# Edge passes of a graph kernel: stores eight tiles behind the loads, seven message buffers, a shared broadcast buffer

## The diff under test

SyncE's store of a gelu tile comes eight steps behind the loads in place of six. The message ring has seven buffers in place of four, with a semaphore for each. The broadcast rows get no buffers of their own; they use seven of the 28 tiles of `x2`, which is written in the third pass only. The two scratch outputs of the third pass, whose values nobody reads, become single.

```diff
@@ -909,8 +909,7 @@
         rs_d = ring("rs_d", [P, ET])
         minus_d = ring("minus_d", [P, ET])
         shift_d = ring("shift_d", [P, ET])
-        dst_row = ring("dst_row", [P, 7, P])
-        msg = ring("msg", [P, RING, D])
+        msg = ring("msg", [P, 7, D])
         own = ring("own", [P, 7, D])
         tot = ring("tot", [P, 2, D])
         et_hi = ring("et_hi", [P, 2, KC, P], F32R)
@@ -918,13 +917,14 @@
         eo = ring("eo", [P, RING, D])
         xe = eo
         x2 = ring("x2", [P, U, D])
+        dst_row = x2[:, 14:21, 0:P]
         sum_e = ring("sum_e", [P, ET])
         minus_mean = ring("minus_mean", [P, ET])
         square_e = ring("square_e", [P, ET])
-        junk_a = ring("junk_a", [P, 2, D])
+        junk_a = ring("junk_a", [P, D])
         veps3 = ring("veps3", [P, ET])
         one_e = ring("one_e", [P, ET])
-        junk3 = ring("junk3", [P, 2, D])
+        junk3 = ring("junk3", [P, D])
 
         (e_pro, e_ready, same_done, carry_done, sum_done, tot_done, et_done, eh_done, el_done, pz_done, eo_done, x2e_done,
          mean3_done, sq3_done, eps3_done, pow3_done, sc3_done, dot3_done, fin3_done) = (sem(k) for k in (
@@ -932,8 +932,8 @@
             "pz_done", "eo_done", "x2e_done", "mean3_done", "sq3_done", "eps3_done", "pow3_done", "sc3_done", "dot3_done",
             "fin3_done"))
         e_var, powd_done, scd_done, on_done = (sem(k) for k in ("e_var", "powd_done", "scd_done", "on_done"))
-        M_LD, XE_LD, E_ST, OUT_ST = (sems(k) for k in ("m_ld", "xe_ld", "e_st", "oute_st"))
-        DR_LD, O_LD = sems("dr_ld", 7), sems("o_ld", 7)
+        XE_LD, E_ST, OUT_ST = (sems(k) for k in ("xe_ld", "e_st", "oute_st"))
+        DR_LD, O_LD, M_LD = sems("dr_ld", 7), sems("o_ld", 7), sems("m_ld", 7)
 
         pS, pE, pZ = bank[0:2], bank[2:4], bank[4:6]
         ext3 = [None] + [r[EXT:ROWS, :].rearrange("(t p) d -> t p d", p=P) for r in rows[1:]]
@@ -994,10 +994,10 @@
                 for layer in range(2):
                     for s in range(RING):
                         at_least(sp, E_ST[s], 16 * layer * ROUNDS)
-                    stages = [*([] if layer else [(load_row, 0)]), (load_own(layer), 0), (store_tile(layer), 6)]
+                    stages = [*([] if layer else [(load_row, 0)]), (load_own(layer), 0), (store_tile(layer), 8)]
                     plain(0, U, ET, stages, U)
                     turning(sp, U, ET, stages, U)
-                    plain(ET, ET + 6, ET, stages, U)
+                    plain(ET, ET + 8, ET, stages, U)
                 for s in range(RING):
                     sp.wait_ge(E_ST[s], 32 * ROUNDS)
                 last_visit(sp, [(load_own(2), 0), (load_x, 3), (store_edge, 22)], 22)
@@ -1010,10 +1010,10 @@
                 def fetch(layer, t):
 
                     n = layer * ET + t
-                    at_least(pool, sum_done, n - RING + 1)
+                    at_least(pool, sum_done, n - 6)
                     ids = src_i[:, t:t + 1] if layer == 0 else got_src[:, t, 1:2]
-                    g.indirect_dma_start(out=msg[:, t % RING, :], out_offset=None, in_=rows[layer],
-                                         in_offset=bass.IndirectOffsetOnAxis(ap=ids, axis=0)).then_inc(M_LD[t % RING], 16)
+                    g.indirect_dma_start(out=msg[:, t % 7, :], out_offset=None, in_=rows[layer],
+                                         in_offset=bass.IndirectOffsetOnAxis(ap=ids, axis=0)).then_inc(M_LD[t % 7], 16)
 
                 def power(c):
                     cols = slice(c * 4, c * 4 + 4)
@@ -1060,7 +1060,7 @@
                         n = total(layer, v)
                         at_least(pe, tot_done, n - 1)
                         pe.wait_ge(carry_done, n + 1)
-                        t_.matmul(pS[v.at(2)][:, 0:D], same[:, v.n, :], msg[:, v.at(RING), :], start=True,
+                        t_.matmul(pS[v.at(2)][:, 0:D], same[:, v.n, :], msg[:, v.at(7), :], start=True,
                                   stop=True).then_inc(sum_done, 1)
                     return stage
 
@@ -1115,9 +1115,9 @@
 
                 def spread_tile(v):
 
-                    alone(act, sq3_done, v.n - 1)
+                    alone(act, sq3_done, v.n)
                     alone(act, mean3_done, v.turn(4) + 1)
-                    nc.scalar.activation(junk_a[:, v.at(2), :], x2[:, v.at(U), :], ACT.Square,
+                    nc.scalar.activation(junk_a[:, :], x2[:, v.at(U), :], ACT.Square,
                                          bias=minus_mean[:, bass.ds(v.n, 1)],
                                          accum_out=square_e[:, bass.ds(v.n, 1)]).then_inc(sq3_done, 1)
 
@@ -1167,13 +1167,13 @@
                     def stage(v):
 
                         n = total(layer, v)
-                        dve.wait_ge(M_LD[v.at(RING)], 16 * (rounds(layer, v) + 1))
+                        dve.wait_ge(M_LD[v.at(7)], 16 * (v.turn(7) + layer * (ET // 7) + 1))
                         if isinstance(v.n, int) and v.n == 0:
                             v_.engine_nop().then_inc(carry_done, 1)
                             return
                         dve.wait_ge(sum_done, n)
-                        v_.scalar_tensor_tensor(out=msg[:, v.at(RING), :], in0=pS[(v.off - 1) % 2][:, 0:D],
-                                                scalar=carry_by[:, bass.ds(v.n, 1)], in1=msg[:, v.at(RING), :],
+                        v_.scalar_tensor_tensor(out=msg[:, v.at(7), :], in0=pS[(v.off - 1) % 2][:, 0:D],
+                                                scalar=carry_by[:, bass.ds(v.n, 1)], in1=msg[:, v.at(7), :],
                                                 op0=ALU.mult, op1=ALU.add).then_inc(carry_done, 1)
                     return stage
 
@@ -1233,9 +1233,9 @@
                                          ALU.add).then_inc(sc3_done, 1)
 
                 def route(v):
-                    at_least(dve, dot3_done, v.n - 1)
+                    at_least(dve, dot3_done, v.n)
                     alone(dve, mean3_done, v.turn(4) + 1)
-                    v_.scalar_tensor_tensor(out=junk3[:, v.at(2), :], in0=x2[:, v.at(U), :],
+                    v_.scalar_tensor_tensor(out=junk3[:, :], in0=x2[:, v.at(U), :],
                                             scalar=minus_mean[:, bass.ds(v.n, 1)],
                                             in1=wr_row[:, :], op0=ALU.add, op1=ALU.mult,
                                             accum_out=dot_e[:, bass.ds(v.n, 1)]).then_inc(dot3_done, 1)
```

## The computation

```python
def _gcn_layer(x, src, dst, norm, W, b, n_nodes):
    h = x @ W
    msg = h[src] * norm[:, None]
    out = jax.ops.segment_sum(msg, dst, num_segments=n_nodes)
    return out + b
...
x = _gcn_layer(x_piece, src, dst, norm, W1, b1, n_nodes)
x = jax.nn.gelu(x)
x = _gcn_layer(x, src, dst, norm, W2, b2, n_nodes)
x = jax.nn.gelu(x)
x = _gcn_layer(x, src, dst, norm, W3, b3, n_nodes)
```

## Baseline

| | |
|---|---|
| time, median of 3 runs | 4070.44 us (4068.85 to 4072.03) |
| time of the profiled execution, and its span | 4084.46 us, 4082.6 us |
| busy share of the span | TensorE 85%, VectorE 70%, GpSimd 63%, ScalarE 55% |
| first edge pass, first and last mask made | 1379.6 to 1798.4 us, 2.13 us a tile |
| gathers of the second and third pass | 1808.2 to 2521.8 us |
| waits of SyncE's stores L983 for gelu, 1400 to 2600 us | 195.1 us, 257 times |
| waits of SyncE's own-row loads L977 for `tot`, same stretch | 5.6 us, 11 times |

### Its profile

One profiled execution on the slowest core, in us unless ns is written; L12 is line 12 of the kernel. 1 busy time (PEld: TensorE's weight loads), 2 busy tenths in 40 slices (PEclk: granted clock), 3 DMA queues, 4 the chain that ended last, 5 costly groups with the idle time before them and its releaser, 6 DMA issues. The chain is left out here.

```text
span 4082.6 us, 90481 instructions
## 1 busy us (share of the span) xinstructions
PE 3489.8 (85%) x24452; PEld 3196.2 (78%) x24452; DVE 2850.9 (70%) x8852; ACT 2249.7 (55%) x4527; POOL 2591.5 (63%) x2712
## 2 busy tenths in 40 slices
PE   4999999999999677779989887001999999999998
PEld 3998999999999566668877775001999999999997
DVE  3888999999888676667769998673445445445444
ACT  2677677677777455554446666000555555555554
POOL 4886677777878665555556665776555555555555
PEclk8999999999999899999999999555999999999999
DMA  5987888888665477768878887553111111111110
GB/s 96 178 231 230 275 278 287 273 285 273 213 207 200 150 215 215 210 201 248 243 231 241 262 256 240 170 180 115 44 45 42 50 43 43 50 42 45 47 31 16
DMA packets 525256, 683.94 MB, mean 168 GB/s; under 512 B 100772, under 2 KB 355899, under 8 KB 524767
## 3 DMA queue, kind: packets, MB, share of 16 engines
q1 hardware_dynamic: 427058, 506.24, 40.7%
q0 software_dynamic: 93456, 173.60, 15.1%
q10 hardware_dynamic: 4400, 0.05, 0.1%
HBM read 328.59 MB, written 363.29 MB: 169 GB/s over the span
## 5 line engine op out<-in xcount | busy, mean ns | idle before, releaser
L1799 DVE TENSOR_TENSOR hid_lo<-hid,hid_hi 128x512 fp32r<-128x512 f32 x416 | 287.6, 691 | 586.1 <-ACT hid_hi L1760 586.1
L396 PE MATMUL bank<-w_hi,xt_lo 128*128 128x256 f32 x2352 | 663.8, 282 | 0.0
L395 PE MATMUL bank<-w_lo,xt_hi 128*128 128x256 f32 x2352 | 662.6, 282 | 0.0
L394 PE MATMUL bank<-w_hi,xt_hi 128*128 128x256 f32 x2352 | 662.5, 282 | 0.0
L1756 ACT ACTIVATE hid<-bank,fb_col 128x512 f32<-128x512 f32 x416 | 287.0, 690 | 553.2 <-PE bank L1697 553.2
L1015 POOL DMA_INDIRECT msg<-rows,got_src x392 | 394.5, 1006 | 285.3 <-PE bank L1063 243.6
L1063 PE MATMUL bank<-msg,same 128*128 128x256 f32 x1176 | 382.8, 408 | 157.0 <-DVE msg L1175 118.7
L1711 PE MATMUL bank<-f_hi,hid_hi 128*128 128x256 f32 x1664 | 473.2, 284 | 0.0
L1714 PE MATMUL bank<-f_lo,hid_hi 128*128 128x256 f32 x1664 | 470.9, 283 | 0.0
L1713 PE MATMUL bank<-f_hi,hid_lo 128*128 128x256 f32 x1664 | 470.6, 283 | 0.0
L395 PEld LDWEIGHTS bank<-w_lo,xt_hi 128*128 128x128 f32 x2352 | 446.5, 190 | 26.4
(11 more groups left out here) (290 smaller groups left out, 10634.2 us busy)
## 6 DMA issues: line engine op xcount, KB each, us to landing
rows<-hid SPq DMA_DIRECT2D x392, 256.0 KB
rows<-n SPq DMA_DIRECT2D x196, 256.0 KB
rows<-eo SPq DMA_DIRECT2D x392, 128.0 KB
own<-rows SPq DMA_DIRECT2D x392, 128.0 KB
xin<-in_x_dram SPq DMA_DIRECT2D x195, 256.0 KB, 3.2
out_dram<-xin SPq DMA_DIRECT2D x195, 256.0 KB, 4.2
x_dst<-xd SPq DMA_DIRECT2D x98, 256.0 KB
own<-x_dst SPq DMA_DIRECT2D x196, 128.0 KB
```

The lines of the kernel that those rows point to most:

```text
L394: nc.tensor.matmul(out_ps, hi(k), whi(k), start=False, stop=False, skip_group_check=True)
L395: nc.tensor.matmul(out_ps, hi(k), wlo(k), start=False, stop=False, skip_group_check=True)
L396: last = nc.tensor.matmul(out_ps, lo(k), whi(k), start=False, stop=(k == KC - 1), skip_group_check=True)
L1799: v_.tensor_tensor(hid_lo[:, f % 4, :], hid[:, f % 2, :], hid_hi[:, f % 4, :].bitcast(F32), ALU.subtract).then_inc(hl_done, 1)
```

## Timing with the edit

The edit saved 2.3% of the run time.

The kernel after took 3972.14 us (median of 4 runs, 3971.59 to 3973.22) beside 4069.64 us for the kernel before (median of 4 runs): a ratio of 0.9765, 95% interval 0.9748 to 0.9781, 97.5 us less.

What follows compares the result with a forecast made beforehand. The prediction took the DMA engines, at a busy share of 0.87 in the first pass, to limit the gain. Its terms, 68 us for rows and 15 us for messages, gave 4070 less 83, about 3988 us, range 3950 to 4035.

Steps and rivals of the forecast that it cites:

- Why the rows were late: First edge pass: SyncE waits for a tile's gelu before issuing the next loads; VectorE stands still 113.8 us for broadcast rows.
- How late they were: Edge passes: a row is asked for five tiles less 3.65 us ahead, 7.0 us; eight behind makes it 7.6 us.
- The feared lengthening of the transfer queues: Pass one: earlier loads only lengthen queues, each of 196 gathers 0.2 us later, about 4110 us; chance of slower 0.04.
- The first pass was to give 68 us: First edge pass: of VectorE's 113.8 us standing still for broadcast rows, 68 us come out.
- The price: First edge pass: 310 us of DMA transfers at a busy share of 0.87 take 356 us instead of 424.
- The store itself still leaves when its gelu is done: Edge passes: the store's departure is unchanged, so the ring of four gelu tiles is not held longer.
- The messages were to give 15 us: Seven message buffers remove half of the roughly 30 us of late messages outside the pass starts, 15 us.
- The third pass was to stay: Third edge pass: VectorE is busy 329.14 of 340 us, so nothing is gained there.
- both terms: The two gains forecast: 68 us from the first pass's row waits and 15 us from late messages.

## Afterwards

### Why the prediction was right

The main cause of the 97.5 us is that SyncE, which issues in order, held the broadcast rows of the first edge pass behind a wait for gelu. With those row loads moved two steps earlier and nothing else changed, the kernel took 3999.72 us beside 4068.25, a ratio of 0.9838 (0.9820 to 0.9856), and VectorE's wait for rows went from 113.8 us to 0.8. The store eight behind alone gave the same, 4001.55 us. The second cause is the four message buffers: with seven, and the store left six behind, the kernel took 4047.47 us, a ratio of 0.9947 (0.9931 to 0.9963), and the second pass was 302.7 us long instead of 325.5.

- Why the rows were late: the prediction put it on the store's wait for gelu, which stands ahead of the next loads. The two runs above show that. The Trainium skill, "DMA: Bandwidth & Descriptors", section "Anatomy of one DMA — SWDGE (gpsimd) path", says that DMA engines do not wait on semaphores and that such a wait happens on the issuing sequencer. The trace agrees for SyncE's queue: its wait for gelu in this pass, 100.5 us in 94 waits, stood ahead of loads that themselves waited 1.8 us in all.
- How late they were: the prediction reckoned that a row is asked for five tiles less 3.65 us before its use, 7.0 us, and 7.6 us after the change. That was too much. By the trace of the kernel before it was 4.3 us (median of 150 tiles), and the row took 3.9 us from its issue to its landing; with 7.0 us few rows would have been late, and the gain held only because the true lead was the shorter one. The reckoning left out the gelu's own 0.38 us, some 0.75 us from its end to the issue of the row, that a mask starts 0.7 us before the sum of two tiles earlier, and that a gelu comes later than 3.65 us after its sum when TensorE has been held up (median 4.0 us). With the store's lag alone the row was asked for 5.6 us ahead, with the whole change only 4.6, since SyncE then ran late itself. The feared lengthening of the transfer queues came to 0.3 us: a row landed 4.2 us after its issue in place of 3.9.
- The first pass was to give 68 us, and gave 83.4 in the traces, of which up to 15 us may be the long execution that was profiled before. Between the whole change with the store left six behind and the kernel after, it is 75.4 us (423.0 to 347.6). The price took the DMA engines at a share of 0.87 as the bound, 356 us for the pass. It took 347.6 at 0.88, but that the two lie so close is in part luck: with the rows of two tiles in one transfer the same bytes took 330.6 us at 0.89, at 273 GB/s in place of 260. So 356 us was no floor; whether a share near 0.9 is a limit, no run here shows. What the trace of the kernel after shows in the way is SyncE's issuing: three issues a tile, 1.6 us; in 196 tiles its stores waited for gelu only 12 times, and they went out 1.8 us after their gelu in place of 0.2. The pairs also bring every second row a tile earlier; that share of the 17 us was not parted.
- "The store itself still leaves when its gelu is done": that step failed. Once SyncE is busy all the time, a store leaves when its turn comes, and ScalarE waited for free gelu buffers 27.6 us, 36 times, which it had not done before. With the store's lag alone that wait was 2.3 us, 5 times, and SyncE's stores still waited for gelu 24 times, so it is the whole change, with SyncE out of time, that holds the gelu ring longer.
- The messages were to give 15 us, half of the late ones. All of them went: 29 waits of 40.3 us became the one at the start of the pass, 9.8 us, and the second pass lost 23.0 us (20.2 beside the kernel with the store's lag alone, 322.7 to 302.5). The shared buffer and the scratch rows are not used in that pass.
- The third pass was to stay, and did: 399.8 and 400.1 us. The single scratch rows and the shared buffer show no cost.

So the mechanism was right and both terms were too small: 83 us were forecast (4070 less 83 is 3987, not 3988) and 97.5 measured.

The store eight behind alone gave 66.7 us in the whole time, the seven buffers with the store six behind 20.8, 87.5 together; with intervals of about 8 and 6.5 us either way that is not clearly less than 97.5. The parts do meet in the first pass: with the store's lag alone, the gathers became late there (39.4 us in 59 waits), which seven buffers bring down to 4.5 us.

### What to carry to other kernels

Where one queue issues loads and stores in order, look at what each store waits for: every load behind it starts no sooner than that. Count the lead of a load from the event that lets it be issued, not from the depth of its buffers, and read it from the trace: here seven row buffers were worth 4.3 us, about two tiles, when a row took 3.9 us to land. When such a wait is gone, the next limits are the queue's own issue time and the rings of the other transfers; both are read from the same trace.

### What the runs showed of the hardware

SyncE's issue of a transfer is not free: in a stretch of the kernel after without waits the profile gives 0.33 to 0.36 us for each, and the next one starts 0.51 to 0.56 us after the start of the last. A broadcast of two rows, 128 KB, was issued in 0.38 us beside 0.33 for one of 64 KB, so here the larger transfer cost the queue little more than the small one.

Now and then one issue takes far longer: 16 of the 588 in the first pass of the kernel after took 0.9 us or more, up to 1.98 us (1.32 us for a store at 1628.02 us). Each of the 16 overlaps in time with a packet of 16 KB on queue 8, which the profile calls "instruction" and which has 19 packets in that stretch; in the kernel before 14 of 15 do. That SyncE then waits for its own code is the likely reason, but no run here tested it.
